# Attention and expert loops written out in a vision-transformer block on one core

### What does this kernel compute?

```python
# 1. token mixing over the views
dots = einsum('bsf,bntf->bnst', base, others)
sim = dots / n1[:, None, :, None] / n2[:, :, None, :]
aligned = einsum('bnst,bntf->bnsf', sim, others)
h = concat([base, aligned]) @ W.T + b            # 32 x 128 x 256
# 2. attention with 16 heads of 16, one shared K and V
x = layernorm(h)
Q, K, V = x @ Wq + bq, x @ Wk + bk, x @ Wv + bv
h = h + (softmax(Q K^T / 4) V) @ Wo + bo
# 3. 8 experts, the best one for each token
x = layernorm(h)
h = h + top1_weight * (silu(x @ W1[e] + b1[e]) @ W2[e] + b2[e])
```

### What does the change do?

`run_steps` no longer makes an engine loop: it writes out every step, so that each item number, address and semaphore value is a constant, except the expert's number, which is still loaded from memory. `wait_alone`, which puts a separate empty instruction behind a wait on a register's value, now makes a plain wait everywhere, since no value is a register's. Waits on values of zero or less are left out, and conditions such as "use > 0" are decided when the program is made. Every engine does its work in the same order.

```diff
@@ -34,15 +34,7 @@
 
 def run_steps(eng, count, lag, step, unroll=2):
 
-
-
-    lead = -(-(lag + 2) // unroll) * unroll
-    for j in range(lead):
-        step(j // unroll, j % unroll)
-    with eng.Fori(lead // unroll, count // unroll) as i:
-        for u in range(unroll):
-            step(i, u)
-    for j in range(count // unroll * unroll, count + lag):
+    for j in range(count + lag):
         step(j // unroll, j % unroll)
```

### What did one profiled run look like?

The page is one execution under the profiler, slowest core; times in us unless marked ns, Lnnn a source line. Parts: engine busy times, 40 slices in busy tenths (PEclk is TensorE's granted clock), DMA queues, the critical chain, the costliest instruction groups (busy, mean ns, idle before and its releaser), DMA issues. The chain is left out here.

```text
span 809.9 us, 19110 instructions
## 1 busy us (share of the span) xinstructions
PE 710.5 (88%) x5631; PEld 633.6 (78%) x5631; DVE 605.9 (75%) x1217; ACT 533.9 (66%) x1062; POOL 479.4 (59%) x857
## 2 busy tenths in 40 slices
PE   3799999999869999999999435999979989899796
PEld 3799999999746767666666234999979989888795
DVE  3688788788658888888887484888758868777584
ACT  5777777777446767776675213887758777677582
POOL 3456656655544555555554356577667767676674
PEclk9899999999959999999999855999989999999899
DMA  8555555454000111111111065676646676666420
GB/s 252 187 170 170 172 169 181 159 180 131 2 1 28 37 48 40 40 40 40 41 45 41 33 214 165 208 225 225 213 149 207 233 233 213 228 208 230 137 72 1
DMA packets 62462, 108.71 MB, mean 134 GB/s; under 512 B 9521, under 2 KB 44592, under 8 KB 62416
## 3 DMA queue, kind: packets, MB, share of 16 engines
q1 hardware_dynamic: 54624, 94.55, 35.5%
q0 software_dynamic: 6976, 13.30, 5.2%
q10 hardware_dynamic: 816, 0.30, 0.1%
HBM read 98.92 MB, written 14.42 MB: 140 GB/s over the span
## 5 line engine op out<-in xcount | busy, mean ns | idle before, releaser
L136 DVE TENSOR_TENSOR w_lo<-w_in,w_hi 128x512 fp32r<-128x512 f32 x138 | 118.9, 864 | 0.0
L1145 ACT ACTIVATE hidden<-wide,b_cols 128x256 f32<-128x256 f32 x184 | 77.2, 470 | 50.5 <-PE wide L142 50.5
L140 PE MATMUL bank<-w_hi,hidden_hi 128*128 128x256 f32 x368 | 107.3, 291 | 0.0
L140 PE MATMUL wide<-slotT_hi,w_hi 128*128 128x256 f32 x368 | 105.1, 285 | 1.4 <-DVE slotT_lo L136 1.4
L141 PE MATMUL bank<-w_lo,hidden_hi 128*128 128x256 f32 x368 | 105.3, 286 | 0.0
L142 PE MATMUL bank<-w_hi,hidden_lo 128*128 128x256 f32 x368 | 105.2, 286 | 0.0
L141 PE MATMUL wide<-slotT_lo,w_hi 128*128 128x256 f32 x368 | 104.9, 285 | 0.0
L142 PE MATMUL wide<-slotT_hi,w_lo 128*128 128x256 f32 x368 | 104.7, 285 | 0.0
L385 ACT ACTIVATE dots_hi<-wide,inv_norm 128x384 fp32r<-128x384 f32 x96 | 55.8, 581 | 51.4 <-PE wide L142 47.7
L1048 POOL DMA_INDIRECT out<-finished,scatter_ids x46 | 57.8, 1257 | 47.3 <-POOL scatter_ids L1045 33.4
L814 DVE TENSOR_REDUCE neg_max<-wide 128x8 f32<-128x1024 f32 x64 | 78.1, 1222 | 9.5 <-PE wide L651 9.3
(11 more groups left out here) (202 smaller groups left out, 2154.9 us busy)
## 6 DMA issues: line engine op xcount, KB each, us to landing
w_in<-in_L_ffn_W SPq DMA_DIRECT2D x46, 1024.0 KB
xT_in<-in_xT SPq DMA_DIRECT2D x32, 512.0 KB, 3.4
xin<-in_x SPq DMA_DIRECT2D x32, 512.0 KB, 3.3
residual_rows<-row SPq DMA_DIRECT2D x32, 128.0 KB, 1.7
normed_rows<-row SPq DMA_DIRECT2D x32, 128.0 KB, 1.7
b_rows<-in_L_ffn_b SPq DMA_DIRECT2D x23, 128.0 KB
hb_all<-in_tok_wT SPq DMA_DIRECT2D x4, 256.0 KB, 6.5
qT<-max_T SPq DMA_DIRECT2D x64, 4.0 KB, 1.7
```

Source lines behind the costliest of these rows:

```text
L136: return nc.vector.tensor_tensor(dst, src, hi_part.bitcast(fp32), ALU.subtract)
L140: nc.tensor.matmul(acc, a_hi, b_hi, start=first, stop=False)
L1145: last = nc.scalar.activation(hidden[:, c, :], wide[:, p, (c % 2) * SLOT_TOKENS:(c % 2 + 1) * SLOT_TOKENS], ACT.Silu, bias=b1_cols[k][:, c ...
```

### How long did it take before?

| | |
|---|---|
| time, median of 3 runs | 814.52 us (814.29 to 816.93) |
| profiled execution, its own time | 812.11 us |
| profiled execution, span | 809.9 us |
| busy share: TensorE, VectorE, ScalarE, GpSimd | 88%, 75%, 66%, 59% |
| instructions in the trace | 19,110 |
| TensorE in 511.5 to 525.0 us | busy 13.50 us, 117 matmuls |
| TensorE in 714.0 to 727.5 us | busy 11.48 us, 96 matmuls |
| TensorE's waits for gathered rows (L1120), 540 to 780 us | 20.5 us in 21 waits, the longest 4.6 us |
| DMA packets of instructions (queues 8 and 14) | 46 |

### Did it help?

Faster: a run takes 0.62% less time than it did.

| | before | after |
|---|---|---|
| time, median of 14 runs each, taken together | 815.04 us (811.77 to 816.93) | 809.92 us (806.07 to 813.94) |
| ratio | | 0.9938, 95% interval 0.9918 to 0.9957 |
| profiled execution, its own time | 812.11 us | 810.71 us |
| profiled execution, span | 809.9 us | 809.0 us |

The change made the kernel 5.1 us faster, 0.6%. The two profiled executions differ by 1.4 us only: that of before lies near the low end of its runs, that of after above its median. Their spans differ by 0.9 us, and part of that is chance: up to the first gate product of attention, where the code is the same, the kernel before takes 258.96 us and the kernel after 257.38 us. So the two traces can show single mechanisms, but not the whole gain.

The account below looks back on a forecast made before the run. The prediction took TensorE to pace attention and GpSimd's chain to pace the expert stage. Savings of 1.7 us and 1.8 us sum to 3.5 us, taking 814.5 to 811.0 us, in a range of 803 to 818 us.

Parts of the forecast that it names:

- its two terms: Savings of 1.7 us in attention's looped steps and 1.8 us in the expert stage, summing to 3.5 us.
- Attention, the steps: In attention, paced by TensorE, 24 looped steps go from 6.65 to 6.58 us each, saving 1.7 us.
- Experts, the pace: In the expert stage GpSimd's unbroken chain sets the pace, 13.7 us a step, while TensorE waits 20.5 us for gathered rows.
- given back in full: Expert stage: GpSimd's copy-to-gather gaps shrink from 0.84 to 0.79 us, twice a step; 1.8 us over 18 steps.
- their variation as a risk: Expert stage: GpSimd's operations vary from 1.0 to 2.0 us; worse phases against VectorE would lose something, no size given.
- The feared stall for instructions: Fetching longer code: five 2.07 us idles on GpSimd's chain would cost 10 us, giving about 821 us; slower had chance 0.18.

### Why was the prediction right in its sum, and in one of its two terms?

**The forecast was 3.5 us, 814.5 to 811.0 us; measured were 5.1 us, with a 95% interval of 3.5 to 6.7 us (0.9957 and 0.9918 of 815.04).** The direction and the order of size were right, and 811.0 us against 809.9 us is well inside the stated range. That the sum came so close is partly luck: of its two terms, that of the experts did not come as forecast, and gains that the forecast put at nothing stand in its place.

**Attention, the steps: right, 1.7 us forecast, 1.4 to 1.6 us found.** The forecast took the price of a looped step from the trace of before, where written-out and looped steps stand side by side, 6.58 and 6.65 us. After the change all steps but one take 6.58 us. TensorE takes 158.0 us for 24 steps that took 159.4 us; with attention alone written out it is 157.9 us. The forecast is a little high because the first ten looped steps, from which it was taken, were the longest: later a turn of four steps cost 0.23 us, 0.06 us a step.

**Attention, what follows from it: missed.** The forecast had attention's gain end with its steps. In nine traces the first slot of the experts took 16.2 to 16.7 us where attention is written out and 16.8 to 17.6 us where it is looped, about 0.8 us less, with the granted clock rising from half to full sooner. With attention alone written out the whole kernel gained 3.1 us. That interval, 0.9 to 5.2 us, would hold 1.7 us as well; it is the nine traces that show the further part.

**Experts, the pace: right.** The forecast said that GpSimd's chain of copies, gathers and scatters sets the pace of this stage and not TensorE. With two copies and their waits taken out of this chain, 2.1 us a step, the kernel took 778.5 us, 34 us less than the kernel before on that chip (that kernel has all loops written out as well), and TensorE ran through at 11.95 us a slot.

**Experts, the saving "given back in full": wrong.** The gaps between copy and gather did shrink by 0.07 us each, 2.5 us in 36 of them, and all gaps of the chain together by 1.8 us, as forecast. But GpSimd's own operations grew: 171.4 us before, 173.1 us after, and the eighteen steps took 246.4 and 246.3 us. With GpSimd's expert steps alone written out the gaps shrank by 1.4 us, the operations grew by 2.6 us, and the kernel did not get faster: 1.0019 of the time before (1.0001 to 1.0036). The forecast took the durations of GpSimd's operations as fixed, "the gathers, the scatters and their own durations stay", and only named their variation as a risk. They are not fixed: a copy takes 0.19 us alone and 0.63 us in the mean when it begins while VectorE works on two operands in SBUF. Where the second operand of VectorE's subtractions for the split weights and `hidden` was read from zeros in PSUM, with operations of the same size (this kernel leaves out the low parts), GpSimd's eighteen steps took 213.0 us instead of 246.3 us and the whole kernel 777.3 us. An earlier start is thus worth something only if it does not fall into the next VectorE operation. That the shorter gaps made the operations longer in this way is inferred from two differences: with the operand in PSUM the two forms differ by 0.2 us in their operations, with it in SBUF by 1.7 us.

**Loops and longer code by themselves: nothing in the expert stage.** With these hold-ups out of the way, seventeen slots took 201.05 us written out and looped. The feared stall for instructions did not come: 88 instead of 46 packets of instructions, but the one unexplained idle time of GpSimd is 2.00 us in the trace after and was 2.07 us before.

**Main cause, and what stays open.** The main cause that is shown is the loops' price in and right behind attention, not in the paced expert steps: 1.4 to 1.6 us over 24 steps of attention and about 0.8 us in the first slot of the experts. Another 0.4 us lies outside the span of the records, with no cause shown. The clearest evidence is the pair without hold-ups. With VectorE's second operand in PSUM, the kernel after took 777.3 us (775.7 to 778.2) and the kernel before 780.5 us (780.0 to 782.0), four runs each. Of the 3.2 us between them, 1.6 us are attention and 1.3 us the first slot. Attention alone written out, with the operand in SBUF, gave 3.1 us (0.9 to 5.2 us). The change also turned waits on registers' values into waits on constants; the runs do not tell the price of these from that of the loops' turns.

That leaves about 2 of the 5.1 us, whose own interval goes from 3.5 to 6.7 us, and this rest is open. With all expert steps alone written out the kernel took 0.9951 of the time before (0.9932 to 0.9969), 4.0 us less, while GpSimd's expert steps alone gave 1.0019 and those of the other engines alone 0.9997 (0.9973 to 1.0020). As the loops themselves cost nothing there without hold-ups, one account is that the two chains fall against each other in another rhythm when both are written out. That is argued, not shown, and the traces, one execution of each kernel, speak rather against it: none of the profiled executions with all expert steps written out has a shorter chain than the kernel before (246.3 and 249.0 us against 246.4 us), and from the second slot to the end the three kernels with GpSimd written out take 303.9 to 304.6 us, those with GpSimd looped 301.9 to 302.4 us. A rival is the granted clock. In every kernel where GpSimd sets the pace it falls to half two to four times between the second slot and the last 25 us, for 13.7 to 23.9 us in all, and in the three kernels where TensorE sets the pace it does not fall there. Which is cause and which effect was not tried.

### What carries over to other kernels?

A kernel whose loop has a written-out lead and tail holds the price of the loop in its own trace: compare the spacing of the same operation in both parts, on the engine that sets the pace. This comparison misses what the loop costs outside its steps (here about 0.8 us in the first slot of the next stage). A cost taken off a pacing GpSimd chain is worth its face value only if the durations in that chain are fixed; first look whether its short operations end together with VectorE operations of two SBUF operands. If they do, the hold-ups and the number of operations in the chain are where the time is (here 32 to 36 us for either), and the form of the loop is worth one to five.

### What did the runs show of the hardware that was not expected?

- Moving one operand of VectorE's subtraction from SBUF to PSUM left its own duration at 0.69 us for 128x512 and took 46 us of hold-ups off GpSimd (171.4 to 125.1 us of operations, both looped).
- A kernel paced by a chain with hold-ups scatters more. The kernel after spread over 7.9 us in 14 runs and the other kernels of this kind over 4.1 to 11.8 us in 9 to 26 runs; without hold-ups, or with GpSimd's chain short enough for TensorE to set the pace, the kernels spread over 1.3 to 2.5 us in 4 runs each. A single profile of a kernel of the first kind can miss the gain: that of experts alone written out lay 3.0 us above its median.
- This scatter goes with the granted clock. The four fastest of the 14 runs of after (806.1 to 808.4 us) had mean clocks of 0.946 to 0.949, the three slowest (813.0 to 813.9 us) 0.937 to 0.939. It is not shown which of the two follows from the other.
- Savings of loops did not add up: in the expert stage, parts of 1.0019 and 0.9997 of the time before made 0.9951 together. Their product would be 1.0016, outside the interval of the whole (0.9932 to 0.9969).
